# A graph attention loop whose products of TensorE are read one round later, and node numbers taken as columns of a product

### Which function is being tuned?

```python
h = (x @ W).reshape(n, H, DOUT)                 # n nodes, H = 4, DOUT = 64
a_src = (h * att_src).sum(-1)                   # one number per node and head
a_dst = (h * att_dst).sum(-1)
e = leaky_relu(a_src[src] + a_dst[dst], 0.2)    # one logit per edge and head
p = exp(e - segment_max(e, dst)[dst])
out = segment_sum(p * h[src], dst) / segment_sum(p, dst)
```

### Which lines change?

In `gat_loop` the stages get other lags and another order, up to a lag of 9, so that nearly every product of PE is read in the round after the one that makes it. The four banks of shown heads become two halves, each shown and read by itself (`show_first`, `show_last`, `see_first`, `see_last`). The sum is the last product of PE's round. PSUM places of `mix`, `bring_top` and the sum, and the parts of logits and maxima, are doubled; placing matrices and logits get ten places. In `gat_nodes` DVE first multiplies W by the attention vectors and reduces, so that the numbers come out as 8 more columns of the product; two small copies a block take them out of PSUM. Each fifth of the table is stored as soon as it is done and its part of the accumulator cleared as soon as it is stored. GATv2's `turn_parts` reads the first 128 columns of the widened `m.parts`.

```diff
 # gat_loop
-        adst_ps, here_ps = m.ps[4][:, 0:K], m.ps[4][:, K:2 * K]
+        adst_ps = [m.ps[4 + q][:, 0:K] for q in (1, 0)]
+        here_ps = [m.ps[4 + q][:, K:2 * K] for q in (0, 1)]
+        sum_ps = [m.ps[4 + q][:, 2 * K:2 * K + WA] for q in (0, 1)]
...
 # DVE
-            def see(t, u, turn, b):
-                for q in (0, 1):
-                    dve.wait_ge(shown, 2 * t + q + 1)
-                    ins = nc.vector.tensor_reduce(m.seen[:, 2 * q:2 * q + 2], m.psum[:, 2 * q:2 * q + 2, :], AX.X, ALU.max)
-                ins.then_inc(seen, 1)
+            def see_first(t, u, turn, b):
+                dve.wait_ge(shown, 2 * t + 1)
+                nc.vector.tensor_reduce(m.seen[:, 0:2], m.psum[:, 0:2, :], AX.X, ALU.max).then_inc(seen, 1)
+
+            def see_last(t, u, turn, b):
+                dve.wait_ge(shown, 2 * t + 2)
+                nc.vector.tensor_reduce(m.seen[:, 2:4], m.psum[:, 2:4, :], AX.X, ALU.max).then_inc(seen, 1)
...
-            straight([(2, see), (4, rescale), (1, sum_parts), (2, raise_top), (3, take_top), (1, add_src), (2, top_high_part),
-                            (3, sink), (1, leak), (2, top_low_part), (3, bound), (1, high_part), (2, round_top),
-                            (1, low_part), (2, drop), (0, place), (2, set_top), (3, weigh), (4, add_group)],
+            straight([(5, see_first), (9, add_group), (5, see_last), (8, weigh), (8, rescale),
+                      (2, sum_parts), (5, raise_top), (7, take_top), (2, add_src), (5, top_high_part), (7, sink), (2, leak),
+                      (5, top_low_part), (7, bound), (2, high_part), (5, round_top), (2, low_part), (5, drop), (0, place),
+                      (5, set_top)],
...
 # ACT
-            pipelined(act, [(2, copy_turned), (3, shrinkage), (4, weigh_late), (1, mask), (3, choose), (3, exponentials),
-                            (3, weigh_early)])
+            pipelined(act, [(4, copy_turned), (7, choose), (8, weigh), (6, shrinkage), (1, mask), (7, exponentials)])
...
 # PE
+            def show_first(t, u, turn, b):
+                pe.wait_ge(masked, t + 1)
+                pe.wait_ge(copied, t + 1)
+                if not isinstance(t, int) or t >= 1:
+                    pe.wait_ge(seen, 2 * t - 1)
+                show_heads(u, (0, 1))
+
+            def show_last(t, u, turn, b):
+                after(pe, seen, t, 1, 2)
+                show_heads(u, (2, 3))
...
-                after(pe, done, t, 1)
+                after(pe, done, t, 2)
...
-            pipelined(pe, [(2, mask_first_heads), (2, turn_parts), (2, mask_last_heads), (2, show_logits), (3, bring_top),
-                           (1, mix), (3, flip), (4, sum_group)],
+            pipelined(pe, [(1, mix), (6, bring_top), (6, flip), (4, show_first), (4, show_last), (3, turn_parts),
+                           (8, sum_group)],
 # gat_nodes
-            store_table(m, sp, table, by_src, 2, written)
-            sp.wait_ge(written, 16 * CHUNKS)
+            for q, b in enumerate(range(0, NB, n)):
+                sp.wait_ge(taken, b + n)
+                sp.dma_start(rows[:, b:b + n, :], m.acc[:, b:b + n, :]).then_inc(written[q], 16)
+            for q in range(CHUNKS):
+                sp.wait_ge(written[q], 16)
...
-            product_by_blocks(nc, m, pe, D, loaded, 1, turned, moved, product, taken)
+            pe.wait_ge(ready, 4)
+            product_by_blocks(nc, m, pe, D + 2 * HEADS, loaded, 1, turned, moved, product, taken)
...
+                act.wait_ge(numbers, b + 1)
...
             for b in range(NB):
...
+                dve.wait_ge(product, b + 1)
+                nc.vector.tensor_copy(m.adst[:, b, :], m.ps[4 + b % 4][:, by_dst])
+                nc.vector.tensor_copy(m.acc[:, b, WA:WA + HEADS], m.ps[4 + b % 4][:, by_src]).then_inc(numbers, 1)
...
-            dve.wait_ge(written, 16 * CHUNKS)
-            nc.vector.memset(m.acc[:, :, :], 0.0).then_inc(cleared, 1)
+            nc.vector.memset(m.acc[:, NB, :], 0.0).then_inc(cleared, 1)
+            n = NB // CHUNKS
+            for q, b in enumerate(range(0, NB, n)):
+                dve.wait_ge(written[q], 16)
+                nc.vector.memset(m.acc[:, b:b + n, :], 0.0).then_inc(cleared, 1)
```

More of the change, by code:

```diff
@@ L1066, in turn_parts @@
                 pe.wait_ge(parts, t + 1)
-                nc.tensor.matmul(turn_ps[:, 0:P], m.parts[:, :], m.ident_bf[:, :], start=True,
+                nc.tensor.matmul(turn_ps[:, 0:P], m.parts[:, 0:P], m.ident_bf[:, :], start=True,
                                  stop=True).then_inc(turned, 1)
@@ L1213, in sink @@
                 dve.wait_ge(here, t + 1)
-                nc.vector.tensor_tensor(m.here[:, :], m.here[:, :], m.lgs[u % R][:, :], ALU.add).then_inc(below, 1)
+                nc.vector.tensor_tensor(m.here[:, :], m.here[:, :], lgs[u % RG], ALU.add).then_inc(below, 1)
             def bound(t, u, turn, b):
@@ L1241, in _ @@
             new, kept = m.new[:, 0:H], m.new_rest[:, 0:H]
-            new_hi, new_md, new_lo = three(m.new3[:, 0:3 * H])
+            top_parts_of = [three(p) for p in new3]
             def top_high_part(t, u, turn, b):
                 dve.wait_ge(raised, t + 1)
-                after(dve, top_here, t, 1)
-                nc.vector.tensor_copy(new_hi, new).then_inc(top_hi, 1)
+                after(dve, top_here, t, 2)
+                nc.vector.tensor_copy(top_parts_of[u % 2][0], new).then_inc(top_hi, 1)
             def top_low_part(t, u, turn, b):
                 dve.wait_ge(top_hi, t + 1)
+                new_hi, new_md, _ = top_parts_of[u % 2]
                 nc.vector.tensor_tensor(new_md, new, new_hi, ALU.subtract).then_inc(top_parts, 1)
@@ L1299, in _, with weigh @@
             pairs_of = [(j, h) for j in range(DVE_TILES, T) for h in range(H)]
-            early = 3
-            def weigh(u, some):
+            def weigh(t, u, turn, b):
                 r = u % R
-                for j, h in some:
+                act.wait_ge(exps, t + 1)
+                for j, h in pairs_of:
                     part = m.gath[u % RG][:, j, h * (DH + 1):(h + 1) * (DH + 1)]
                     ins = nc.scalar.mul(part, part, m.ex[r][:, j * H + h:j * H + h + 1])
[L1307 to L1314, removed]
+                ins.then_inc(act_weighed, 1)
             def mask(t, u, turn, b):
@@ L1341, in bring_top @@
                 pe.wait_ge(top_parts, t + 1)
[L1342 removed]
+                after(pe, here, t, 2)
                 for j in range(T):
[L1344 to L1345 removed]
+                    mm = nc.tensor.matmul(here_ps[u % 2][:, j * 3 * H:(j + 1) * 3 * H], ohT[u % RG][:, j * P:(j + 1) * P],
+                                          new3[u % 2], start=True, stop=True)
                 mm.then_inc(top_here, 1)
@@ L1349, in turn_parts, with show_heads @@
                 pe.wait_ge(parts, t + 1)
-                nc.tensor.matmul(turn_ps[:, 0:P], m.parts[:, :], m.ident_bf[:, :], start=True,
+                nc.tensor.matmul(turn_ps[:, 0:P], logit_parts[u % 2], m.ident_bf[:, :], start=True,
                                  stop=True).then_inc(turned, 1)
-            def mask_heads(u, heads_of):
+            def show_heads(u, heads_of):
                 for h in heads_of:
                     nc.tensor.matmul(m.ps[h][:, :], m.ident_bf[:, :], m.off[u % R][:, :], start=True, stop=False)
[L1358 to L1368, removed]
+                for h in heads_of:
                     for j in range(T):
@@ L1625, in gat_nodes @@
     with stage_of(nc, name) as (st, block):
-        loaded, taken, filled, written = st.sem("loaded"), st.sem("taken"), st.sem("filled"), st.sem("written")
+        loaded, taken, filled, written = st.sem("loaded"), st.sem("taken"), st.sem("filled"), st.sems("written", CHUNKS)
         turned, moved, product = st.sem("turned"), st.sem("moved"), st.sem("product")
         heads = m.acc[:, 0:NB, 0:WA].rearrange("p b (h c) -> p b h c", h=HEADS)
-        by_src, by_dst, cleared, parts = st.sem("by_src"), st.sem("by_dst"), st.sem("cleared"), st.sem("parts")
+        weighed, ready, numbers, cleared, parts = (
+            st.sem(k) for k in ("weighed", "ready", "numbers", "cleared", "parts"))
+        by_src, by_dst = slice(D, D + HEADS), slice(D + HEADS, D + 2 * HEADS)
         @block.sync
```

80 lines of the change are left out of this document (44 added, 36 removed).

### What does the profiler show before the change?

One profiled execution on the slowest core, in us unless ns is written; L12 is line 12 of the kernel. 1 busy time (PEld: TensorE's weight loads), 2 busy tenths in 40 slices (PEclk: granted clock), 3 DMA queues, 4 the chain that ended last, 5 costly groups with the idle time before them and its releaser, 6 DMA issues. The chain is left out here.

```text
span 6543.7 us, 112039 instructions
## 1 busy us (share of the span) xinstructions
PE 5095.2 (78%) x28558; PEld 3587.3 (55%) x28559; DVE 4671.1 (71%) x17329; ACT 3263.8 (50%) x8196; POOL 3182.5 (49%) x3441
## 2 busy tenths in 40 slices
PE   4999999957888888766888888876377777777599
PEld 2444446835666566553665666555245555554388
DVE  8999993446777777775776777767578777787801
ACT  4777772025555555543554555554355555555510
POOL 3444445625665556623555556551355555555200
PEclk9999999979999999997999999998699999999899
DMA  2233347824444444413444444441234343433164
GB/s 57 61 90 101 112 117 266 308 85 102 108 109 105 104 106 110 106 47 83 106 103 100 104 107 108 104 102 34 79 100 103 101 102 100 102 101 99 47 160 114
DMA packets 606520, 695.48 MB, mean 106 GB/s; under 512 B 243043, under 2 KB 512656, under 8 KB 599802
## 3 DMA queue, kind: packets, MB, share of 16 engines
q0 software_dynamic: 128832, 362.75, 21.9%
q1 hardware_dynamic: 477370, 329.75, 18.4%
HBM read 589.91 MB, written 102.19 MB: 106 GB/s over the span
## 5 line engine op out<-in xcount | busy, mean ns | idle before, releaser
L943 POOL DMA_INDIRECT gath<-table,src_col x880 | 851.7, 968 | 864.4 <-issue 589.5
L943 POOL DMA_INDIRECT h<-table,src_col x880 | 849.7, 966 | 591.1 <-issue 591.1
L1082 PE MATMUL psum<-xr 128*128 x3520 | 1042.8, 398 | 34.4 <-ACT xr L1044 34.4
L1231 DVE TENSOR_REDUCE seen<-psum 128x2 f32<-128x1024 f32 x440 | 529.4, 1223 | 281.7 <-remote 146.5
L670 DVE SCALAR_TENSOR_TENSOR xr<-xr,gath,psum 128x259 f32<-128x259 f32 x1440 | 685.7, 476 | 7.6 <-PE psum L656 4.0
L1160 POOL DMA_INDIRECT gath<-table,src_col x440 | 429.3, 976 | 499.9 <-issue 499.9
L1082 PEld LDWEIGHTS psum<-xr 128*128 128x128 f32 x3520 | 551.4, 198 | 202.3 <-issue 54.2
L1031 ACT CAST rows<-psum 128x128 bf16<-128x128 f32 x440 | 117.1, 266 | 1085.4 <-PE psum L1067 570.5
L962 DVE SCALAR_TENSOR_TENSOR zs<-zs,mean 128x256 f32<-128x256 f32 x1760 | 649.0, 423 | 0.0
L968 DVE TENSOR_REDUCE seen<-psum 128x1 f32<-128x512 f32 x440 | 303.4, 690 | 448.5 <-remote 219.0
L1160 POOL DMA_INDIRECT h<-table,src_col x440 | 425.2, 966 | 300.2 <-issue 300.2
(11 more groups left out here) (324 smaller groups left out, 11630.3 us busy)
## 6 DMA issues: line engine op xcount, KB each, us to landing
locrow<-g_locb SPq DMA_DIRECT2D x660, 128.0 KB
pairs<-xr SPq DMA_DIRECT2D x640, 115.5 KB
xr<-pairs SPq DMA_DIRECT2D x13, 1716.0 KB
gath<-table,src_col POOLq DMA_INDIRECT x1320
h<-table,src_col POOLq DMA_INDIRECT x1320
xr<-pairs SPq DMA_DIRECT2D x25, 832.0 KB
acc<-pairs SPq DMA_DIRECT2D x12, 1716.0 KB
xr<-pairs SPq DMA_DIRECT2D x13, 1584.0 KB
```

Of the source, the lines that this page charges most:

```text
L943: pool.indirect_dma_start(m.gath[r][:, j, :], None, table, bass.IndirectOffsetOnAxis(m.src_col[r][:, j:j + 1], 0)).then_inc(gathered[r], 16)
L1082: nc.tensor.matmul(zb[q][:, j, :], m.hot[r][:, j, :], blk(m.xr, b, 0, D), start=True, stop=False)
L1231: ins = nc.vector.tensor_reduce(m.seen[:, 2 * q:2 * q + 2], m.psum[:, 2 * q:2 * q + 2, :], AX.X, ALU.max)
```

### How long did it take before?

| what | us |
|---|---|
| median of 3 runs | 6580.87 (6580.22 to 6601.82) |
| the profiled execution | 6545.47 |
| its span | 6543.7 |
| busy in the span: PE, DVE, ACT, POOL | 5095.2, 4671.1, 3263.8, 3182.5 |
| `gat_nodes`, first work of PE to the end of the last memset | 4602.79 to 4649.97 |
| GAT loop, first gather to the last add | 4653.41 to 6175.3 |

### Faster or slower?

The kernel now needs 0.62% less time.

The changed kernel takes 6543.0 us in the median of 6 runs (6536.05 to 6556.36), the kernel before 6583.8 (6 runs): ratio 0.9938, interval 0.9921 to 0.9954. The forecast was 6550. The two profiled executions are only 9.4 us apart, 6536.05 and 6545.47, so their stages have to be compared one by one.

The account below looks back on a forecast made before the run. The prediction took a circle of POOL's gathers and the late-noticed sum to bound the GAT loop. Terms -31 + 5 - 6.5 = -32.5 on the median 6580.87 gave 6548, stated as 6550 us; range 6440 to 6615.

Parts of the forecast that it names:

- The circle stays: GAT loop: POOL's gathers delay the sum's notice, the sum starts the next gathers; 0.75 + 3.76 + 2.01 = 6.52 us.
- rival of free notices: GAT loop: gathers are not the cause, late reading cures all waits, DVE bounds at 5.32 us; -290, so 6290; chance 0.08.
- The steady rounds: GAT loop, groups 10 to 219: fewer rounds with a late sum, period 6.707 to 6.56 us, -31 us.
- Five more rounds: GAT loop: 229 rounds instead of 224 because the deepest lag grows from 4 to 9; +5 us in sum.
- the filling: Start of the GAT loop: first sums come some five rounds later, in partly filled rounds; +8 us.
- The draining: End of the GAT loop: ten rounds without gathers may fall from 5.45 to 5.1 us each; -3 us.
- Node numbers: Node stage (gat_nodes): node numbers as columns of the product and clearing by fifths; -6.5 us.
- The late start of PE: Node stage: eight DVE instructions on W and a handover come before PE may start; +2.9 us.
- ACT's end: Node stage: ACT ends at 4636.4 to 4638.6 in the trace, instead of 4632.25.
- the last piece lands, then one fifth is cleared: End of the node stage: after the last store only a 1.2 us memset remains, ending 5.7 to 7.9 us earlier.
- PE's clock: GAT loop rival: one long pause per round lowers PE's clock more often, 7.5 us a round, 6616 us; chance 0.20.

Follow-up runs that it names:

- the next twelve: Kernel before and changed kernel timed again, both with two sparse-product waits comparing with a number cut to 16 bits: medians 6582.69 and 6555.47 us.

### Why was the prediction right?

*The circle stays* was right and is shown: it has the forecast lengths (0.74, 3.80, 2.12), the period falls with a gather less whatever the bytes, and PE's notices, and only PE's, come late beside gathers and on time without. Its rival of free notices is out. The Trainium skill's rule beside it ("SBUF — State Buffer", "Who interferes with whom") does not foresee this: no port is shared, and the notice is late all the same. Why POOL's gathers hold back PE's notices stays open; only that they do is shown. The one thing that the Trainium skill's rule names was met on the way, a cast of DVE held by POOL's clearing (1.53 instead of 0.17).

One reading behind it was too narrow. Rows 4 are not the ordinary round of the kernel before: only in 60 of 207 steady rounds of that trace (28 and 25 in the two others) does the first gather start 0.74 after DVE's add of the sum that it waits for. Mostly DVE, which has the add last in its list, reads that sum later. POOL's own pause, from the start of a last gather to the next first one, has the quartiles 2.73, 2.80 and 2.93, near the 2.76 of rows 4; so the circle runs through POOL's wait and not through DVE's reading.

*The steady rounds* were the mis-sized term: -31 forecast, 1394.6 - 1409.2 = -14.6 measured over three traces each (6.743 to 6.673 a group). The forecast took 6.56 as what would be left, from the 6.52 of one clean round. What the change took away is the kind of round that it was meant to take away: rounds in which the sum itself is late and the gathers start 0.78 after its end. Before there are 50, 54 and 60 of them in 207, at 7.1 in the mean; changed, 8, 17 and 18. But the other rounds stood at 6.59 to 6.64 in the mean before, not at 6.52, and stand at 6.61 to 6.69 now. The medians of all periods are 6.62 to 6.66 before and 6.59 to 6.67 changed.

*Five more rounds:* the filling was +8 forecast, 72.1 - 65.1 = +7.0 measured. The draining was -3 and is 54.1 - 54.4 = -0.3. Its first rounds do run at 4.6 to 5.0, but in the last 26 us PE's granted clock is 0.61 in the mean, after 1.00 in the 22 us before, in which PE was busy 19.21; a sum takes 3.80 instead of 1.97, and DVE waits 4.60 for it.

*Node numbers:* -6.5 forecast, -4.9 measured (from W's transfer's issue to the first gather 53.37, 54.37, 54.12 before and 49.21, 48.86, 49.14 after). The late start of PE (2.79 after W; forecast 2.9) and ACT's end (34.9 after W; forecast 33.6 to 35.8) were right. The step that failed is "the last piece lands, then one fifth is cleared": all five memsets stand behind the last block's numbers in DVE's order, 1.16 and 0.22 each, and so 8.0 us pass from ACT's end to the last one's, where I had 5.7.

*PE's clock* did not decide: 0.93 in both stretches, in spite of a pause of 2.40 before the flip of each round. The Trainium skill ("TensorE: Matmul & The Clock Gate", section "HAM oscillation — how this bites in real kernels") tells of a kernel whose clock falls in every pause of waiting; the steady rounds do not agree with it as the prediction drew on it. In the draining the clock does fall, behind pauses of 1.6 and 1.4 us, so the length of a pause alone does not tell the two apart here; why it falls there stays open.

The terms sum to -14.6 + 7.0 - 0.3 - 4.9 = -13. The timed differences are -41 in the first six runs and -27 in the next twelve, and the -45 to -9 of the second holds the -13 too. All lie on the forecast's side, but the agreement of -41 with -32.5 is partly chance: the unchanged GATv2 loops alone move a trace by tens of us, and whether the rest of the difference is theirs was not separated.

### What carries over to other kernels?

Before reordering readers, ask what releases them: where a notice comes late because another engine's work holds it, reading it a round later only hides it until the one notice that starts that work again. Take a gather away to see what bounds without it; the same reordering was worth 0.66 us a group then instead of 0.07. Before a clean round is taken as the ordinary one, count how many rounds look like it. And with stages that wander by more than the change, compare stages over several traces, not one pair of totals.

### What was not expected of the hardware?

Notices of PE were held while POOL issued gathers without a pause: the sum's came late in 189 of 198 steady rounds of the changed kernel, by 1.87 us in the median, and those of DVE and ACT in none. The same bytes by a plain DMA in place of one gather did not lengthen the period (5.42 us a group against 5.39 without them). Beside a clearing of 1.32 us by POOL a cast of DVE took 1.53 us instead of 0.17, while an addition of two operands in SBUF that fell into a clearing (L1201, 19 times) took its 0.16. A signal of POOL to itself cost 0.024 us of the circle when one was left out, and 0.05 to 0.07 each in a row of 55.
